# Masked attention over 4096 nodes: scores turned from keys on partitions to queries on partitions, with a running maximum

## The chip, the cores and the metric

One Trainium2 chip, one program on its 8 cores. Each core computes 512 of the 4096 output rows from the whole of x and its own 512 rows of the adjacency matrix; the cores don't talk to each other. The metric is the device time in microseconds (us) of the slowest core.

## What is computed

The reference, cut to what matters (x is 4096 by 512, adj 4096 by 4096 with zeros and ones, most of them zero):

```python
h = maximum(layernorm(x), 0.0)
q = h @ W_q.T + b_q
k = h @ W_k.T + b_k
v = h @ W_v.T + b_v
z = (q @ k.T) / sqrt(512)
z = z * adj
z = where(z == 0.0, -10000.0, z)
out = x + relu(softmax(z, axis=1) @ v)
```

## The kernel before

Both kernels rewrite the algebra in the same way. With M = W_q.T W_k, the scores of a core's own 512 queries against any node t are (h_own M) h_t, plus a term that depends on the query alone. So a core first forms M (`product_m`, L498, in f32), then `g`, the product of M and its own first four tiles of h (L535, 48 matmuls), and then needs only h of the 32 tiles of 128 nodes, as keys and as values. W_v is applied at the end, to the 512 averaged rows (L570). Each f32 quantity that enters a large product is split in two f16 parts, high and low, and a product is three f16 matmuls: high by high, low by high, high by low (`HI_LO`).

The kernel before puts the keys on partitions. For each tile t of 128 nodes, in this order:

- DVE takes the statistics (`row_stats` L728) and, for four tiles at a time, the reciprocal root in 12 small operations (`root_op`, L739 to L756). ACT normalises (L581) and writes the high part of h (L586); GpSimd (POOL) writes the low part (`low_h` L359).
- TensorE (PE) transposes both f16 parts, 8 transposes of 128 by 128 a tile (`turn` L449), and ACT copies them out (L592).
- `score` (L466): 12 matmuls of 128x512 give z of 128 keys by 512 queries in one PSUM bank. Two tiles make a pair, held in a slot of 128x1024 f32. Of the even tile DVE makes the evacuation, with the bias added (L775), and the product with adj (L778); of the odd one ACT makes the evacuation (L614) and GpSimd both other steps (L370, L372).
- DVE turns a pair's zeros into the mask and negates (L784), and keeps a running minimum (L798). The maximum over the keys runs across partitions, so it is only known after half of the keys (8 pairs, a GROUP), by a reduction over partitions on GpSimd (`find_floor` L376). Only then can the half be lowered by it (L817), put through exp (ACT, L620), split (ACT L626, DVE L824) and used: `weigh` (L485), 24 matmuls of 128x512 a pair, with the values h stationary and the weights p moving, into four banks of 128 columns of h by 512 queries. GpSimd and DVE also add up the weights (L385, L833).
- The first half's result is faded by exp of the difference of the two maxima and added. Then the 60 matmuls of L570 with W_v, the division and the residual (L1051, L1054), and the stores.

Each engine works through its own list of instructions in order; semaphores join them. PE's list is: warm-up, M, four turns, g, then for s in 0..31 `score(s)`, `turn(s + 4)` and, from s = 21 on, every second step one `weigh`; then the rest of the weighs, and L570. SyncE (SP) issues all loads and stores in a written order.

Of the kernel before, what the change touches and what calls it, by code (L numbers as in the profile page):

```python
# [11 lines left out]
LARGEST = bass.bass_isa.ReduceOp.max  # L12
TOTAL = bass.bass_isa.ReduceOp.add
# [11 lines left out]
PAIRS = TILES // 2  # L25
GROUP = PAIRS // 2
X_BUFS = 3
ADJ_BUFS = 2
SLOTS = 11
LAG = 2  # L30
TURN_AHEAD = 4
NORM_AHEAD = 6
STATS_AHEAD = 12
ROOT_AHEAD = 10
ROOT_STEP = 4
ROOT_OPS = 12
# [3 lines left out]
TINY = 1e-30  # L40
MAGIC = float(0x5F3759DF)
# [3 lines left out]
G_SCALE = 2.0 ** -14  # L45
O_SCALE = 2.0 ** -25
WV_SCALE = 2.0 ** 15
DVE_TILES = (2, 3)
LOG_P_SCALE = 9.70406052783923
WARM_UPS = 8  # L50
WV_SPLIT_AT = PAIRS - 2
HI_LO = ((0, 0), (1, 0), (0, 1))


def adj_preln_attention(nc, x, adj_t, wq, bq, wk, bk, wv_t, bv, out):

    ctx = ExitStack()  # L60
    with ctx:
# [9 lines left out]
        h_rows = sb("h_rows", [P, TILES, 2, DIM], F16)  # L71
        slots = sb("slots", [P, SLOTS, 2, ROWS], F32)
        hT = sb("hT", [P, 2, KC, QUAD * P], F16)
        g_pair = sb("g_pair", [P, 2, KC, ROWS], F16)
        bias_all = sb("bias_all", [P, ROWS], F32)
        p_hi = [sb(f"p_hi{u}", [P, 2, ROWS], F16) for u in range(2)]
        p_lo = [sb(f"p_lo{u}", [P, 2, ROWS], F16) for u in range(2)]
        x_buf = [sb(f"x_buf{u}", [P, QUAD, DIM], F32) for u in range(X_BUFS)]
        adj_buf = [sb(f"adj_buf{u}", [P, QUAD, ROWS], F32) for u in range(ADJ_BUFS)]
        wv_all = sb("wv_all", [P, KC, DIM], F32)  # L80
        bv_all = sb("bv_all", [P, DIM], F32)
        run_min = sb("run_min", [P, 2, ROWS], F32)
        acc = [sb(f"acc{u}", [P, 2, ROWS], F32) for u in range(2)]
        half_max = sb("half_max", [P, ROWS], F32)
        floor_all = [sb(f"floor_all{u}", [P, ROWS], F32) for u in range(2)]
        ident = sb("ident", [P, P], F32)
        ident_half = sb("ident_half", [P, P], F16)
        ones = sb("ones", [P, P], F32)
        zeros = sb("zeros", [P, P], F32)
        log_p = sb("log_p", [P, 1], F32)  # L90
# [3 lines left out]
        b_term = sb("b_term", [P, 1], F32)  # L94
        b_square = sb("b_square", [P, KC], F32)
        u_dot = sb("u_dot", [P, QT], F32)
        g_shift = sb("g_shift", [P, KC], F32)
        squares = sb("squares", [P, 2, KC + 1], F32)
        scalar_part = sb("scalar_part", [P, 3], F32)
        scalar_total = sb("scalar_total", [P, 3], F32)  # L100
# [4 lines left out]
        up_inv = sb("up_inv", [P, 1], F32)  # L105
        kappa = sb("kappa", [P, 1], F32)
        stats = sb("stats", [P, QUAD, 6], F32)
        mean_var = sb("mean_var", [P, QUAD, 2], F32)
        var_eps = sb("var_eps", [P, QUAD], F32)
        newton = sb("newton", [P, QUAD], F32)  # L110
        rstd = sb("rstd", [P, TILES], F32)
        shift = sb("shift", [P, TILES], F32)
# [9 lines left out]
        def in_slots(first, count):  # L122
            return slots[:, first:first + count, :, :].rearrange("p s t n -> p (s t n)")


        g_all = in_slots(0, 2).rearrange("p (k n) -> p k n", k=KC)
        w_square = in_slots(0, 4).rearrange("p (j k n) -> p j k n", j=2, k=KC)
        wq_all = in_slots(4, 2).rearrange("p (k n) -> p k n", k=KC)
        wk_all = in_slots(6, 2).rearrange("p (k n) -> p k n", k=KC)
        m_pair = in_slots(8, 3).bitcast(F16)[:, 0:2 * KC * DIM].rearrange("p (s k n) -> p s k n", s=2, k=KC)  # L130
        u_product = in_slots(2, 2).rearrange("p (t n) -> p t n", t=QT)
        w_part, u_part = acc[0][:, 0, :], acc[0][:, 1, :]
        u_row, u_diag = acc[1][:, 0, :], acc[1][:, 1, :]

        fade = half_max

        o_sum, o_rows, x_rows = x_buf[0], x_buf[1], x_buf[2]

        wv_square = adj_buf[0]
        wv_pair, o_pair = [b[:, :, :].rearrange("p t n -> p (t n)").bitcast(F16)  # L140
                           .rearrange("p (s k n) -> p s k n", s=2, k=KC) for b in adj_buf]
        sum_rows = run_min[:, 0, :]
        sum_all = run_min[:, 1, :]

        turn_bank = [pb(f"turn_bank{u}", [P, 2, KC, P], F16) for u in range(2)]
        z_bank = [pb(f"z_bank{u}", [P, ROWS]) for u in range(2)]
        o_bank = [pb(f"o_bank{d}", [P, ROWS]) for d in range(KC)]
        m_bank = g_bank = o_bank
        bias_bank = z_bank[0]
        third_bank = z_bank[0][:, :].bitcast(F16).rearrange("p (s k n) -> p s k n", s=2, k=KC)  # L150
        w_bank = z_bank[1][:, 0:KC]
        sums_bank = z_bank[1][:, 0:QT]
        late_bank = [b[:, :, :, :].rearrange("p s k n -> p (s k n)").bitcast(F32) for b in turn_bank]
        wv_norm_bank = late_bank[1][:, 0:1]

        whole, left, right = slice(0, DIM), slice(0, DIM // 2), slice(DIM // 2, DIM)
        parts = [(t, whole) for t in range(QT - 1)] + [(QT - 1, left), (QT - 1, right)]
        y_bank = [z_bank[0], z_bank[1], late_bank[0], late_bank[1], o_bank[0]]
# [3 lines left out]
        b_loaded = [sem(f"b_loaded{j}") for j in range(2)]  # L162
        wv_loaded = sem("wv_loaded")
        bv_loaded = sem("bv_loaded")
        x_first_loaded = [sem(f"x_first_loaded{t}") for t in range(QUAD)]
        x_loaded = [sem(f"x_loaded{u}") for u in range(X_BUFS)]
        x_back = sem("x_back")
        adj_loaded = [sem(f"adj_loaded{u}") for u in range(ADJ_BUFS)]
        stored = [sem(f"stored{n}") for n in range(len(parts))]
        zeros_ready = sem("zeros_ready")  # L170
        ones_ready = sem("ones_ready")
        ident_zero = sem("ident_zero")
        ident_ready = sem("ident_ready")
        log_ready = sem("log_ready")
        ident_half_ready = sem("ident_half_ready")
        w_part_ready = sem("w_part_ready")
        u_part_ready = sem("u_part_ready")
        b_product_ready = sem("b_product_ready")
        b_part_ready = sem("b_part_ready")
        edge_ready = sem("edge_ready")  # L180
        scalar_total_ready = sem("scalar_total_ready")
        b_term_ready = sem("b_term_ready")
# [3 lines left out]
        g_shift_ready = sem("g_shift_ready")  # L186
        u_row_ready = sem("u_row_ready")
        u_product_ready = sem("u_product_ready")
        u_dot_ready = sem("u_dot_ready")
        u_diag_ready = sem("u_diag_ready")  # L190
        bias_ready = sem("bias_ready")
        bias_copied = sem("bias_copied")
        squared = sem("squared")
        square_sum_ready = sem("square_sum_ready")
        scale_seq = sem("scale_seq")
        up_inv_ready = sem("up_inv_ready")
        scale_ready = sem("scale_ready")
        kappa_ready = sem("kappa_ready")
        g_ready = sem("g_ready")
        g_copied = sem("g_copied")  # L200
        g_hi_ready = sem("g_hi_ready")
        g_lo_ready = sem("g_lo_ready")
        stats_ready = sem("stats_ready")
        aggregated = sem("aggregated")
        root_seq = sem("root_seq")
        rstd_ready = sem("rstd_ready")
        normed = sem("normed")
        dve_seq = sem("dve_seq")
        dve_split = sem("dve_split")
        dve_hT_ready = sem("dve_hT_ready")  # L210
        h_hi_ready = sem("h_hi_ready")
        h_lo_ready = sem("h_lo_ready")
        turned = sem("turned")
        hT_ready = sem("hT_ready")
# [43 lines left out]
        def slot(i):  # L258
            return slots[:, i % SLOTS, :, :]

# [826 lines left out]
```

## Time and profile before

| what | value |
|---|---|
| time, median of 3 runs | 292.65 us (292.62 to 306.93) |
| span of the profiled execution, slowest core | 290.8 us |
| spans of the 8 cores | 286.4 to 290.8 us |
| busy in the span: PE, DVE, ACT, GpSimd | 254.6, 234.3, 141.8, 142.2 us |
| mean granted TensorE clock | 0.862 on core 0, 0.933 on core 7 |
| loaded and stored by a core | 22.5 MB |

The profiled execution's own time is its span of 290.8 us and 1.85 us around it, if it is put beside the median. Busy time of PE includes matmuls that were slowed by the granted clock and their overlap in the pipeline, so that a PE at 20 of 20 us is not one at its peak. A mean duration is that of one instruction from its start to its end, longer for matmuls than the step from one to the next.

### The profile page before, as it was taken

The page shows a single profiled execution, that of the slowest core. Times are in us where ns is not written, and L with a number is a line of the kernel's source. Part 1 is how long each engine was busy: PE and PEld are TensorE (multiplying, and loading weights), DVE is VectorE, ACT ScalarE, POOL GpSimd, SP SyncE. Part 2 cuts the span into 40 slices and gives each one's busy share as a digit, 9 for nine tenths or more (in the row PEclk, how much of TensorE's full clock was granted, in tenths as well). Part 3 has the DMA queues.
Part 4 walks back from the last instruction along what each step waited for, and adds up shares of the span by engine and source line. Part 5 has one row for each costly group of instructions (what it writes and reads, how often), then busy time and mean ns, then how long its engine had stood idle before and what let it go on. Part 6 is the DMA issues. An engine that isn't in the chain of part 4 may idle for free.

```text
span 290.8 us, 3435 instructions; the slowest of 8 cores (286.4 to 290.8 us)
## 1 busy us (share of the span) xinstructions
PE 254.6 (88%) x1200; PEld 121.2 (42%) x1200; DVE 234.3 (81%) x337; ACT 141.8 (49%) x203; POOL 142.2 (49%) x93
## 2 busy tenths in 40 slices
PE   8990599999996988969569999999977998899994
PEld 6340344445542433524223545544433443344543
DVE  1667079587999999999189399999998779987855
ACT  4505368677493580946715838323320684346200
POOL 1040631376678194552391998994691189300000
PEclk9886588888886886877886899999997999999998
DMA  3899530014244425040004008000000000000004
GB/s 114 223 352 286 215 143 5 0 17 178 96 146 144 145 81 197 14 144 0 0 2 144 0 14 277 2 2 0 0 0 0 2 0 0 0 2 0 0 3 144
DMA packets 5729, 22.51 MB, mean 77 GB/s; under 512 B 848, under 2 KB 1104, under 8 KB 3664
## 3 DMA queue, kind: packets, MB, share of 16 engines
q1 hardware_dynamic: 5712, 22.29, 23.3%
q8 instruction: 10, 0.16, 0.3%
q14 instruction: 7, 0.06, 0.1%
HBM read 21.24 MB, written 1.05 MB: 77 GB/s over the span
## 4 chain that ended last, share of the span: by engine, by line
PE 46%; DVE 26%; issue 12%; POOL 5%; ACT 4%; DMA 4%; SPq 2%; DVEq 0%; POOLq 0%; ACTq 0%
PE o_bank L485 20%; PE z_bank L466 15%; PE o_bank L535 4%; DMA x_buf<-x 4%; DVE newton L749 4%; DVE stats L728 4%; DVE newton L751 3%; DVE p_lo L824 2%; DVE run_min L798 2%; PE turn_bank L449 2%; DVE slots L775 2%; DVE rstd L754 2%; PE z_bank L570 2%; DVE slots L817 2%; DVE slots L784 1%
## 5 line engine op out<-in xcount | busy, mean ns | idle before, releaser
L466 PE MATMUL z_bank<-g_pair,hT 128*128 128x512 f16 x384 | 105.0, 433 | 7.4 <-DVE slots L775 7.4
L485 PE MATMUL o_bank<-p_hi,h_rows 128*128 128x512 f16 x256 | 69.0, 394 | 0.0
L466 PEld LDWEIGHTS z_bank<-g_pair,hT 128*128 128x128 f16 x384 | 40.3, 108 | 58.7 <-issue 39.9
L359 POOL TENSOR_TENSOR h_rows<-x_buf,h_rows 128x512 f16<-128x512 f32 x30 | 39.6, 1330 | 45.9 <-ACT h_rows L586 32.5
L485 PE MATMUL o_bank<-p_lo,h_rows 128*128 128x512 f16 x128 | 40.0, 396 | 9.3 <-DVE p_lo L824 9.3
L592 ACT COPY hT<-turn_bank 128x1024 f16<-128x1024 f16 x30 | 30.2, 1007 | 25.7 <-PE turn_bank L449 25.5
L370 POOL TENSOR_TENSOR slots<-slots,bias_all 128x512 f32<-128x512 f32 x16 | 26.4, 1651 | 27.5 <-ACT slots L614 27.5
L581 ACT ACTIVATE x_buf<-x_buf,shift,rstd 128x512 f32<-128x512 f32 x30 | 24.5, 816 | 30.3 <-DVE shift L756 30.3
L485 PEld LDWEIGHTS o_bank<-p_hi,h_rows 128*128 128x128 f16 x256 | 25.7, 102 | 31.3 <-issue 6.0
L620 ACT ACTIVATE slots<-slots,log_p 128x1024 f32<-128x1024 f32 x16 | 18.4, 1148 | 41.6 <-DVE slots L817 41.6
L824 DVE TENSOR_TENSOR p_lo<-slots,p_hi 128x1024 f16<-128x1024 f32 x16 | 32.7, 2044 | 5.3 <-ACT p_hi L626 3.0
L449 PE MATMUL turn_bank<-ident_half,h_rows 128*128 128x128 f16 x248 | 22.2, 242 | 13.8 <-POOL h_rows L359 13.8
L372 POOL TENSOR_TENSOR slots<-slots,adj_buf 128x512 f32<-128x512 f32 x16 | 29.2, 1825 | 1.3
L449 PEld LDWEIGHTS turn_bank<-ident_half,h_rows 128*128 128x128 f16 x248 | 18.9, 110 | 25.3 <-POOL h_rows L359 17.3
L817 DVE TENSOR_TENSOR slots<-slots,floor_all 128x1024 f32<-128x1024 f32 x16 | 27.9, 1745 | 1.9 <-POOL floor_all L376 1.9
L784 DVE SCALAR_TENSOR_TENSOR slots<-slots 128x1024 f32<-128x1024 f32 x16 | 22.6, 1410 | 7.5 <-POOL slots L372 7.5
L485 PEld LDWEIGHTS o_bank<-p_lo,h_rows 128*128 128x128 f16 x128 | 12.5, 101 | 26.8 <-DVE p_lo L824 11.8
L385 POOL TENSOR_TENSOR acc<-acc,slots 128x1024 f32<-128x1024 f32 x6 | 19.0, 3166 | 7.5 <-ACT slots L620 7.5
L728 DVE BATCH_NORM_STATS2 stats<-x_buf 128x6 f32<-128x512 f32 x32 | 20.2, 681 | 2.5 <-DMA x_buf<-x 2.5
L626 ACT CAST p_hi<-slots 128x1024 f16<-128x1024 f32 x16 | 16.7, 1045 | 9.6 <-PE o_bank L485 9.3
L798 DVE TENSOR_TENSOR run_min<-run_min,slots 128x1024 f32<-128x1024 f32 x12 | 19.4, 1616 | 0.2
L498 PE MATMUL o_bank<-slots 128*128 128x512 f32 x32 | 18.1, 711 | 1.1 <-DMA slots<-wq 1.1
(115 smaller groups left out, 271.9 us busy)
## 6 DMA issues: line engine op xcount, KB each, us to landing
x_buf<-x SPq DMA_DIRECT2D x8, 1024.0 KB, 6.3
adj_buf<-adj_t SPq DMA_DIRECT2D x8, 1024.0 KB, 5.4
slots<-wk SPq DMA_DIRECT2D x4, 256.0 KB, 6.5
slots<-wq SPq DMA_DIRECT2D x4, 256.0 KB, 6.9
x_buf<-x SPq DMA_DIRECT2D x4, 256.0 KB, 11.0
wv_all<-wv_t SPq DMA_DIRECT2D x1, 1024.0 KB, 22.0
out<-x_buf SPq DMA_DIRECT2D x3, 256.0 KB, 2.7
bv_all<-bv SPq DMA_DIRECT2D x1, 256.0 KB, 22.0
```

The lines of the kernel that those rows point to most:

```text
L359: gp.tensor_tensor(h_rows[:, t, 1, :], x_tile(t), h_rows[:, t, 0, :], ALU.subtract).then_inc(h_lo_ready, 1)
L370: gp.tensor_tensor(half, half, bias_all[:, :], ALU.add).then_inc(biased_odd, 1)
L372: gp.tensor_tensor(half, half, adj_buf[g % ADJ_BUFS][:, t % QUAD, :], ALU.mult).then_inc(weighed_odd, 1)
L449: mm = pe.transpose(turned_in(t)[:, half, k, :], h_rows[:, t, half, k * P:(k + 1) * P], ident_half[:, :])
L466: mm = pe.matmul(bank, hT[:, a, k, block(t)], g_pair[:, b, k, :], start=(k == 0 and m == 0), stop=(k == KC - 1 and m == 2))
L485: mm = pe.matmul(o_bank[d][:, :], h_rows[:, 2 * i + j, a, d * P:(d + 1) * P], w[:, j, :], start=(i == first and j == 0 and m == 0), stop=( ...
L592: sc.copy(hT[:, :, :, block(t)], turned_in(t)).then_inc(hT_ready, 1)
L728: v.bn_stats(stats[:, t % QUAD, :], x_tile(t)).then_inc(stats_ready, 1)
L784: v.scalar_tensor_tensor(out=slot(i), in0=slot(i), scalar=0.0, in1=slot(i), op0=ALU.is_equal, op1=ALU.subtract).then_inc(negated, 1)
L798: v.tensor_tensor(run_min[:, :, :], run_min[:, :, :], slot(i), ALU.min).then_inc(min_seen, 1)
L817: v.tensor_tensor(slot(i), slot(i), floor_all[u][:, :].unsqueeze(1).to_broadcast([P, 2, ROWS]), ALU.add).then_inc(lowered, 1)
L824: v.tensor_tensor(p_lo[i % 2][:, :, :], slot(i), p_hi[i % 2][:, :, :], ALU.subtract).then_inc(p_lo_ready, 1)
```

## The change

The attention part is written anew, with the queries on partitions:

- A unit is 128 own queries by 1024 keys (8 tiles), 16 units, ordered by group of keys: all four query tiles against keys 0 to 1023, then the next 1024. `score(n, half)` is 12 matmuls with g stationary and the transposed h moving, `weigh(n, half)` 12 matmuls with the transposed weights stationary and h moving, 24 and 24 a unit.
- The maximum now runs along the free axis: `evacuate` adds the bias and multiplies by adj in one DVE operation out of PSUM, `find_mask` and `find_max` make mask and row maximum in one operation each over 128x1024, carrying the maximum over from the unit of the same queries before. ACT's exp takes the maximum as its bias and gives the sum of the weights with it. A result is faded and added unit by unit (`add_o`).
- The weights come out as queries by keys and are transposed on PE as f32, 8 transposes a unit (`turn_p`), then split out of PSUM by ACT (`high_p`) and DVE (`low_p`).
- h is kept as 32-bit words with the high f16 in the upper and the low f16 in the lower half. One f32 transpose moves both, 4 a tile (`turn`), and the matmuls read every second f16 as moving operand. ACT copies 128x512 f32.
- GpSimd only makes the constants. Its `low_h`, sums, products and reductions over partitions are gone or are DVE's (`low_h`) and PE's (two products with ones).
- x stays in SBUF whole, adj has 4 buffers, and the loads of W and of the first x tiles are interleaved.

The diff, cut to its core (loops over halves and names that the prediction uses):

```diff
-            def score(t):
+            def turn(t):
+                pe.wait_ge(h_lo_ready, t + 1)
...
+                for k in range(KC):
+                    mm = pe.transpose(to[:, k, :], h_all[:, t, k * P:(k + 1) * P], ident[:, :])
+                mm.then_inc(turned, 1)
+            def score(n, half):
+                k_group, c, i = n // QT, n % QT, 2 * n + half
+                if i >= Z_BANKS:
+                    pe.wait_ge(evacuated, i - Z_BANKS + 1)
...
+                        mm = pe.matmul(z_bank[i % Z_BANKS][:, :], g_pair[:, b, k, c * P:(c + 1) * P],
+                                       hT_pair[:, k_group % 2, half, k, :, (HI, LO)[a]],
+                                       start=(k == 0 and m == 0), stop=(k == KC - 1 and m == 2))
+            def turn_p(n):
+                pe.wait_ge(p_ready, n + 1)
...
+                        mm = pe.transpose(pt_bank[half][:, j * P:(j + 1) * P], s_buf[n % S_BUFS][:, col:col + P], ident[:, :])
+            def weigh(n, half):
+                pe.wait_ge(p_lo_ready, 2 * n + half + 1)
...
+                        mm = pe.matmul(o_bank[n % 2][:, :], pT[n % 2][:, b, j, :],
+                                       h_pair[:, GROUP_TILES * k_group + j, :, (HI, LO)[a]],
...
+            for n in range(UNITS):
+                turns = TURNS.get(n, ())
+                score(n, 0)
+                if turns:
+                    turn(turns[0])
+                if n == UNITS - 1:
+                    turn_o(0)
+                score(n, 1)
+                if n >= 1:
+                    turn_p(n - 1)
+                if len(turns) == 3:
+                    turn(turns[1])
...
+                if n >= 2:
+                    weigh(n - 2, 0)
+                if turns:
+                    turn(turns[-1])
+                if n >= 2:
+                    weigh(n - 2, 1)
+            project(0)
+            turn_p(UNITS - 1)
+            turn_o(1)
+            weigh(UNITS - 2, 0)
+            weigh(UNITS - 2, 1)
+            project(1)
+            weigh(UNITS - 1, 0)
+            turn_o(2)
+            weigh(UNITS - 1, 1)
+            project(2)
+            turn_o(3)
+            project(3)
+            project(4)
...
+            # ACT, before the units
+            rectify(4)
+            high_h(4)
+            for c in range(KC):
+                high_g(c)
+                if c < KC - 1:
+                    rectify(5 + c)
+                    high_h(5 + c)
...
+            # DVE
+            def evacuate(n, half):
+                v.scalar_tensor_tensor(out=s_buf[n % S_BUFS][:, cols], in0=z_bank[i % Z_BANKS][:, :],
+                                       scalar=q_bias[:, n % QT:n % QT + 1], in1=adj_buf[n % ADJ_BUFS][:, cols],
+                                       op0=ALU.add, op1=ALU.mult).then_inc(evacuated, 1)
+            def find_mask(n):
+                v.tensor_scalar(mask[:, :], s_buf[n % S_BUFS][:, :], 0.0, masked_z[:, 0:1], ALU.is_equal, ALU.mult
+                                ).then_inc(mask_ready, 1)
+            def find_max(n):
+                v.tensor_tensor_reduce(out=s, in0=s, in1=mask[:, :], scale=1.0,
+                                       scalar=LOWEST if n < QT else z_max[:, n - QT:n - QT + 1],
+                                       op0=ALU.add, op1=ALU.max, accum_out=z_max[:, n:n + 1]).then_inc(max_ready, 1)
...
+            for n in range(UNITS):
+                evacuate(n, 0)
+                for t in STATS_IN.get(n, ()):
+                    row_stats(t)
+                if n in ROOTS_IN:
+                    roots(ROOTS_IN[n])
+                if n >= 3:
+                    add_o(n - 3)
+                evacuate(n, 1)
+                if ahead:
+                    low_h(ahead[0])
+                find_mask(n)
+                find_max(n)
+                find_exp_bias(n)
+                if n >= 1:
+                    low_p(n - 1, 0)
+                    low_p(n - 1, 1)
+                for t in ahead[1:]:
+                    low_h(t)
```

`STATS_IN` gives units 0 to 3 four tiles each and units 4 to 7 two; `ROOTS_IN` puts a batch of four roots in units 0 and 1 and one of eight in units 3 and 7; `TURNS` gives PE three tiles to turn in units 1 and 2 and two in units 3 to 11, and DVE and ACT prepare them a unit ahead.

## Rows read from the trace of the kernel before

**Rows 1.** The page's busy times, shares of the span and counts.

```profile
PE 254.6 (88%) x1200; PEld 121.2 (42%) x1200; DVE 234.3 (81%) x337; ACT 141.8 (49%) x203; POOL 142.2 (49%) x93
```

**Rows 2.** The chain that ended last, shares of the span by engine.

```profile
PE 46%; DVE 26%; issue 12%; POOL 5%; ACT 4%; DMA 4%; SPq 2%; DVEq 0%; POOLq 0%; ACTq 0%
```

**Rows 3.** Stretches of core 0: length; busy (count) PE, PEld, DVE, ACT, POOL; clock, DMA.

```profile
60.00:80.00 20.00, 20.00 (x108) 9.83 (x107) 17.29 (x32) 12.70 (x18) 14.99 (x11) 0.81 0.30 106
100.00:120.00 20.00, 17.47 (x90) 8.29 (x88) 19.66 (x36) 11.82 (x17) 11.60 (x9) 0.76 0.31 106
180.00:200.00 20.00, 20.00 (x107) 9.51 (x105) 19.86 (x12) 7.63 (x9) 16.03 (x7) 1.00 0.04 17
```

**Rows 4.** Core 4, two of the same stretches.

```profile
60.00:80.00 20.00, 17.30 (x116) 9.15 (x114) 19.59 (x37) 12.98 (x18) 11.92 (x10) 1.00 0.47 157
180.00:200.00 20.00, 20.00 (x106) 9.43 (x104) 19.86 (x13) 7.38 (x8) 13.57 (x7) 1.00 0.00 1
```

**Rows 5.** DVE and POOL in order of time in the score phase: start, length.

```profile
83.77 1.23 DVE L749 TENSOR_TENSOR newton<-rstd 128x4 f32<-128x4 f32 x1
...
85.05 2.20 POOL L372 TENSOR_TENSOR slots<-slots,adj_buf 128x512 f32<-128x512 f32 x1
```

**Rows 6.** The chain in order of time: scores, weights and turns at the two clocks.

```profile
52.47 3.15 PE z_bank L466 x12
55.62 0.53 PE turn_bank L449 x8
...
188.90 0.45 PE turn_bank L449 x8
189.34 5.18 PE o_bank L485 x24
194.53 5.18 PE z_bank L466 x24
...
274.68 0.79 PE z_bank L555 x8
```

**Rows 7.** The f32 warm-ups, of 128 columns, at the lower clock: busy, mean ns.

```profile
L492 PE MATMUL o_bank<-zeros 128*128 128x128 f32 x16 | 3.8, 431 | 1.0 <-POOL zeros L387 1.0
```

**Rows 8.** DVE groups that the new operations are priced by.

```profile
L795 DVE TENSOR_TENSOR run_min<-slots 128x1024 f32<-128x1024 f32 x2 | 2.4, 1219 | 0.0
L830 DVE TENSOR_TENSOR acc<-slots 128x1024 f32<-128x1024 f32 x1 | 2.3, 2291 | 0.0
L938 DVE SCALAR_TENSOR_TENSOR slots<-o_bank,up,slots 128x512 f16<-128x512 f32 x4 | 2.9, 744 | 0.5 <-ACT slots L601 0.5
L852 DVE TENSOR_SCALAR x_buf<-x_buf 128x512 f32<-128x512 f32 x2 | 0.9, 426 | 0.1
```

**Rows 9.** DVE in order of time: statistics and roots of four tiles, POOL idle.

```profile
40.51 2.48 DVE L728 BATCH_NORM_STATS2 stats<-x_buf 128x6 f32<-128x512 f32 x4
...
45.47 0.16 DVE L756 SCALAR_TENSOR_TENSOR shift<-mean_var,rstd 128x4 f32<-128x4 f32 x1
```

**Rows 10.** ACT groups.

```profile
L581 ACT ACTIVATE x_buf<-x_buf,shift,rstd 128x512 f32<-128x512 f32 x30 | 24.5, 816 | 30.3 <-DVE shift L756 30.3
L586 ACT CAST h_rows<-x_buf 128x512 f16<-128x512 f32 x30 | 18.5, 618 | 0.9
L620 ACT ACTIVATE slots<-slots,log_p 128x1024 f32<-128x1024 f32 x16 | 18.4, 1148 | 41.6 <-DVE slots L817 41.6
```

**Rows 11.** The chain from the first x tile to the end of g.

```profile
6.18 11.15 DMA x_buf<-x
...
24.89 6.53 issue
31.42 2.27 POOL h_rows L359 x2
...
38.81 9.45 PE o_bank L535 x36
```

**Rows 12.** PE's last products: start, length.

```profile
286.02 1.15 PE L570 MATMUL o_bank<-adj_buf 128*128 128x256 f16 x9
```

More of the change, by code:

```diff
@@ L490, in _ @@
-            pe.wait_ge(zeros_ready, 1)
-            for _ in range(WARM_UPS):
-                pe.matmul(m_bank[0][:, 0:P], zeros[:, :], zeros[:, :], start=True, stop=True)
             def product_m(e, d):
@@ L504, in _ @@
+            pe.wait_ge(zeros_ready, 1)
+            for _ in range(WARM_UPS):
+                pe.matmul(m_bank[0][:, 0:P], zeros[:, :], zeros[:, :], start=True, stop=True)
+            for e in range(KC - 1):
                 for d in range(KC):
                     product_m(e, d)
+            product_m(KC - 1, 0)
+            product_m(KC - 1, 1)
             pe.wait_ge(ones_ready, 1)
+            pe.wait_ge(square_sum_ready, 2)
+            pe.wait_ge(b_part_ready, 1)
+            pe.matmul(total_bank, ones[:, :], scalar_part[:, :], start=True, stop=True).then_inc(total_ready, 1)
@@ L508, in _ @@
+            product_m(KC - 1, 2)
+            product_m(KC - 1, 3)
+            pe.wait_ge(u_part_ready, KC)
+            pe.matmul(u_bank[:, :], ones[:, :], u_part, start=True, stop=True).then_inc(u_row_ready, 1)
+            pe.wait_ge(ident_ready, 1)
+            turn(0)
+            turn(1)
+            turn(2)
+            turn(3)
             pe.wait_ge(w_part_ready, KC)
@@ L599, in high_m @@
+                sc.copy(hT[:, buf, half, :, cols], turned_in(t)).then_inc(hT_ready, 1)
             def high_m(k):
@@ new lines, in high_p, with high_o @@
+            def high_p(n, half):
+                act.wait_ge(p_turned, 2 * n + half + 1)
+                if n >= 2:
+                    act.wait_ge(weighed, n - 1)
+                sc.copy(pT[n % 2][:, 0, QUAD * half:QUAD * half + QUAD, :], columns(pt_bank[half])).then_inc(p_hi_ready, 1)
+            def high_o(c):
+                act.wait_ge(o_turned, c + 1)
+                if c >= 2:
+                    act.wait_ge(y_ready, c - 1)
+                sc.activation(o_pair[c % 2][:, 0, :, :], ht_bank[:, :, :], ACT.Copy, scale=O_SCALE).then_inc(o_hi_ready, 1)
@@ L708, in _ @@
                                       ).then_inc(wv_hi_ready, 1)
-            for d in range(KC):
-                act.wait_ge(o_ready, d + 1)
-                sc.activation(o_pair[:, 0, d, :], o_sum[:, d, :], ACT.Copy, scale=O_SCALE).then_inc(o_hi_ready, 1)
+                if n == UNITS - 1:
+                    high_o(0)
+                exp(n)
+                if n >= QT:
+                    find_fade(n)
+            high_p(UNITS - 1, 0)
+            high_p(UNITS - 1, 1)
+            high_o(1)
+            high_o(2)
+            high_o(3)
         @block_ctx.vector
@@ new lines, in add_o @@
+            def add_o(n):
+                c = n % QT
+                dve.wait_ge(weighed, n + 1)
+                if n < QT:
+                    if n == 0:
+                        dve.wait_ge(g_ready, KC)
+                    v.tensor_copy(o_sum[:, c, :], o_bank[n % 2][:, :]).then_inc(o_added, 1)
+                else:
+                    dve.wait_ge(fade_ready, n - QT + 1)
+                    dve.wait_ge(o_added, n - QT + 1)
+                    v.scalar_tensor_tensor(out=o_sum[:, c, :], in0=o_sum[:, c, :], scalar=fade[:, n:n + 1],
+                                           in1=o_bank[n % 2][:, :], op0=ALU.mult, op1=ALU.add).then_inc(o_added, 1)
@@ L957, in _ @@
+            for c in range(QT):
+                dot_u(c)
+            dve.wait_ge(u_dot_ready, QT)
+            v.tensor_scalar(q_bias[:, :], u_dot[:, :], up_u[:, 0:1], b_term[:, 0:1], ALU.mult, ALU.add
+                            ).then_inc(q_bias_ready, 1)
+            for t in range(QUAD, 2 * QUAD):
+                row_stats(t)
+            roots(1)
+            dve.wait_ge(g_shift_ready, 1)
             low_g(0)
-            quad_stats(2)
+            low_h(4)
             low_g(1)
-            dve.wait_ge(bias_ready, 1)
```

1144 lines of the change are left out of this document (470 added, 674 removed).

## The prediction

> **What bounds the kernel now.** I read the busy times first. PE is at 254.6 us of 290.8 and DVE at 234.3 [rows 1], which looks like a TensorE kernel; but the chain that ended last is only 46% PE, and 26% DVE and 12% issue [rows 2]. So the stretches come next. From 180 to 200 us PE is busy all 20 us at a granted clock of 1.00 (the 2.4 GHz level): there PE is the bound. From 100 to 120 us PE has 17.5 and DVE 19.7 of 20, and on core 4, at clock 1.00, PE has 17.3 and DVE 19.6 already from 60 to 80 us [rows 3, 4]. There DVE is the bound, and the order of time says why: an operation on 4 columns (L749) takes 1.23 us beside a GpSimd product of 2.20 us [rows 5]; with GpSimd idle a whole batch of 12 such operations, with its four aggregations, ends 2.73 us after the statistics, at 45.63 [rows 9]. The two engines hold each other up, and PE waits behind them. The weighing of the first half can't begin before all its keys are scored, so the later part has the rest of PE's work.
>
> What PE must do at clock 1.00: 24 matmuls of 512 columns take 5.18 us, with the scores as with the weights, so 0.216 us each, and 8 f16 transposes 0.45 us [rows 6]. At 0.81 twelve take 3.15 and eight transposes 0.53. The 768 large matmuls are 165.9 us at clock 1.00; the rest of the span is where a gain can lie.
>
> **The change, PE.** The 384 score and 384 weight matmuls stay: 16 units of 48, 10.4 us a unit. Their new stride (every second f16 of the moving operand) stands in no row. The only products whose moving elements are 4 bytes apart are the f32 ones: 16 instructions of 128 columns took 3.8 us at the lower clock, 0.236 each [rows 7], about twice what 128 columns take at 1.2 GHz (128/1.2 = 107 ns). That can be two passes of an f32 value, or a read at half rate, so the bounds of the stride are 0 and a doubling. A gain is excluded: the columns are the same and none was late before. I take 0, as the f16 matmuls are the same instructions as the rows I price them by, and keep the doubling as a rival. The Trainium skill (SBUF — State Buffer, "Door 1: The DMA port swizzle") says that reads at a step run at full rate as long as a 16-byte line gets two hits or more; a step of 4 bytes has four, and by that rule the term is 0. No row here shows it.
>
> Transposes: before, 8 f16 a tile. Now f32, 4 a tile of h, 8 a unit for the weights, 16 for the result. From tile 8 on that is 96 + 128 + 16 = 240. The low bound is the f16 one, 0.45/8 = 0.056 us; the high bound is an f32 product of 128 columns, two instructions of 0.118 each at clock 1.00 (0.236 at half of it), so 0.236 us [rows 6, 7]. Between them stands what f32 stationary loads allow: 8 with a one-column product behind each took 0.79 us, 0.10 each [rows 6]. I take 0.10, the nearest row for an f32 load with one pass behind it: 24 us (13.5 to 56.6).
>
> **DVE and ACT.** A unit on DVE at prices without GpSimd [rows 8, 9]: two evacuations out of PSUM 2 x 0.744; mask over 1024, from 0.426 for 512 by its slope 0.69; maximum 1.22 (2.29 as upper bound, a row of its shape beside GpSimd); two scalars 0.35; two low parts of the weights 1.49; add_o 0.74: 6.0 us. With two `low_h` of 0.744 it is 7.5, with statistics (0.62 a tile) and roots in units 0, 1, 3 and 7 up to 12.9. PE's unit with two turns is 10.36 + 1.6 = 12.0 us, so after unit 3 DVE hides. ACT's unit, with two normalisations of 0.82 + 0.62, exp 1.15 and four copies of at most 0.7, is 6.8 us [rows 10]: hidden. GpSimd's 142 us fall away, and with them the small operations' waits. Loads: adj waits only for evacuation four units back; x quads 6 and 7 are queued on SP behind the adj loads of units 4 and 5, so behind the end of units 0 and 1, 35 us before their statistics. Hidden. The x rows for the residual are queued behind wv's split in unit 13, also early enough.
>
> **The start.** Before, g's products run to 52.5 us; they started at 38.81, held by a GpSimd `low_h` at 31.42, after 6.53 us of issue, though ACT had ended at 24.89 [rows 11]. That hold is gone: x is landed by 17.3, the four statistics and the roots end by 20.5 [rows 9, 11]; DVE then has `low_h` and the scale by 26.6, M's split and the four copies (4 x 0.744 + 2 x 0.7, each waiting for ACT) by 32. g: 48 matmuls, 12.6 us at the old pace (9.45 for 36), to 44.5. But `rectify(4)` stands ahead of `high_g(0)` on ACT and waits for the second roots, which DVE begins only after `dot_u` (3 us), the scalars and four statistics (2.48): 42.5. From there ACT has four `high_g` (1.3 each) and four tiles (1.44 each), 11 us, then `low_g(3)`, `low_h(7)` and `turn(7)`: the first score starts at 55, against 52.47 before [rows 6]. Bounds 51 and 58.
>
> **The sum.** Unit 0's DVE work begins at 57.6. Units 0 to 3 take DVE 11.2 + 12.7 + 9.2 + 12.9 = 46.0; the maximum of unit 3 is known 3.0 before their end, exp 1.15: `turn_p(3)` can run at 101.8. PE needs 42.4 for what stands ahead of it (units 0 to 3 and the scores of 4: 5.2 + 7.2 + 12.4 + 12.0 + 5.6), to 97.4, so it waits 4.4 us in all. Behind it are 14 weighs and 11 scores of 5.18 (129.5), 13 x 0.8 and 15 tiles x 0.4 of turns, 1.6 for the result's and 10.4 for the 60 W_v products: 157.9, to 259.7. The first and last turns of the result wait 1.5 and 1.4 us for add_o, and copy and split. After PE's last product come finish and store, 290.8 - 287.2 = 3.6 [rows 12]. 266.2. For the joints of 12 units I add 0.25 each, 3 us; that is my choice, as from 180 to 200 us PE lost nothing at its joints [rows 3]. The granted clock on core 0 was 0.81 while it only scored and 1.00 once it weighed [rows 3]; if it holds until 90 here, PE gets to `turn_p(3)` at 104: 2.2 more. 271.4 for the span, and 1.85 around it: **273 us**, 7% less.
>
> **The rivals.**
>
> 1. f32 transposes cost a whole f32 product, 0.236 us. Of the 240, 60 come before `turn_p(3)`, 8.2 us of which 4.4 hide; 180 behind it cost 24.5: 273 + 28 = 301. This is the slower side: PE is the bound in my sum, so nothing hides them. It decides from about 0.19 us each on, where the gain of 19.7 us is eaten. For it: only whole f32 products are in the trace. Against it: a transpose is a copy through the array, and the f16 ones stood exactly at 128 columns.
> 2. The clock stays at 0.81 on the slowest core all the way. Core 0 had it from 60 to 80, and core 4 didn't [rows 3, 4]; before, such a core could hide it behind DVE, now it can't: 55 + 42.4/0.81 + 157.9/0.81 + 9.5 + 1.85 = 314. Against it: from 180 on both cores have 1.00 with PE at 20 of 20. The Trainium skill (TensorE: Matmul & The Clock Gate, Part 1) says to budget 13/16 of the clock for dense matmuls on all cores of a die; the row from 180 to 200 disagrees, core 0's from 60 to 80 agrees. Weights that are nearly all zero may be what differs; in the new kernel scores and weights alternate, so a clock between the two, and a time between 273 and 314, is part of this case.
> 3. The stride halves the moving read: 768 x 0.216 more, most of it on the path, about 430. It decides from 26 ns a matmul on.
> 4. A later start (58), and `find_max` at 2.29, which adds 4.3 us in the first four units and puts unit 7 over PE's: 283 to 295.
>
> **How the numbers follow.** Forecast 47%, with 264 (transposes at 0.056) to 284 as its own range; rival 4 12%, rival 1 17%, rival 2 15%, rival 3 9%. What a measurement of this kernel can tell is 2%: 286.8 and 298.5 are the bounds. Faster: the forecast, half of rival 4, and the cheap ends of 1: 0.54. Slower: two thirds of 1, nearly all of 2, and 3: 0.30. Same 0.16. The range runs from 264 to 306; rival 3 and the upper half of 2 stay out, 17%.
>
> **What would show it.** f32 transposes in fours at 0.4 us; 24 score and 24 weigh matmuls at 5.2 each with clock 1.00; the first score at 51 to 58; DVE busy nearly all of units 0, 1 and 3, and 60% from unit 12 on; no small DVE operation over 0.3 us; PE's idle time after unit 4 under 10 us. If twelve scores take much more than 2.6 us at clock 1.00, the stride costs; if PE idles in each unit, an order of work that I held for hidden isn't, and the prediction is wrong.

## The result and the profile after

The new kernel takes 296.52 us (median of 5), the old one 292.62 beside it: ratio 1.0142, interval 1.0121 to 1.0164, so 1.4% slower where I forecast 7% faster. That is clear of the noise, and less than the 2% that the prediction calls a difference. Executions in which one die ran behind the other are left out of all ratios; where only some cores had the lower clock, the text says so and reads the others. I call a core limited where it has the long stretch of 0.81 that is shown below (its mean clock is then under 0.90). In all five executions of the new kernel the slowest cores were limited, so 296.5 is its time with the limit.

The page of the slowest core, its first part and two lines of the second:

```profile
span 294.6 us, 3470 instructions; the slowest of 8 cores (293.2 to 294.6 us)
...
PE 272.8 (93%) x1210; PEld 135.5 (46%) x1210; DVE 177.8 (60%) x410; ACT 123.5 (42%) x216; POOL 1.0 (0%) x8
...
PE   7887994797899999999999999999999999799993
...
PEclk9886887576888888888888899999999999999999
```

and its chain by engine:

```profile
PE 80%; DVE 7%; ACT 4%; issue 4%; DMA 3%; SPq 1%; DVEq 0%
```

Against [rows 1, 2] the change did what it says: VectorE went from 234.3 to 177.8 us, GpSimd is gone, and the chain is 80% PE instead of 46%. But PE itself grew by 18 us, and the last line of digits says why. Stretches of core 6 (columns as in [rows 3]):

```profile
50.00:60.00 10.00, 6.52 (x21) 3.23 (x22) 2.79 (x4) 4.93 (x9) 0.00 (x0) 0.52 0.00 1
60.00:80.00 20.00, 17.08 (x70) 8.09 (x69) 17.74 (x55) 12.02 (x18) 0.00 (x0) 0.76 0.23 80
100.00:120.00 20.00, 20.00 (x88) 9.73 (x86) 14.88 (x32) 10.55 (x17) 0.00 (x0) 0.81 0.15 52
160.00:180.00 20.00, 20.00 (x92) 9.74 (x91) 12.81 (x24) 11.68 (x20) 0.00 (x0) 0.88 0.16 54
180.00:200.00 20.00, 20.00 (x105) 10.39 (x104) 10.88 (x19) 9.80 (x17) 0.00 (x0) 1.00 0.11 31
```

PE is busy all the time from 80 to 240 us, but at 0.81 of its clock until 172 to 174, on all eight cores of this execution: 88 matmuls (transposes counted with them) in 20 us instead of 105. Finer stretches show the two edges, and below them those of the kernel before on core 0:

```profile
10.00:12.00 2.00, 2.00 (x5) 0.80 (x4) 0.00 (x0) 0.00 (x0) 0.00 (x0) 0.81 0.86 270
...
170.00:172.00 2.00, 2.00 (x9) 0.78 (x8) 0.34 (x1) 1.43 (x2) 0.00 (x0) 0.81 0.00 0
172.00:174.00 2.00, 2.00 (x14) 1.45 (x13) 1.49 (x3) 1.00 (x2) 0.00 (x0) 0.94 0.00 0
174.00:176.00 2.00, 2.00 (x11) 0.87 (x10) 1.93 (x4) 0.08 (x1) 0.00 (x0) 1.00 0.77 260
```

```profile
10.00:12.00 2.00, 2.00 (x4) 0.91 (x5) 2.00 (x4) 2.00 (x7) 0.00 (x0) 0.81 1.04 240
160.00:166.00 6.00, 6.00 (x37) 3.08 (x36) 2.25 (x2) 4.68 (x7) 5.92 (x4) 0.81 0.00 0
170.00:172.00 2.00, 2.00 (x11) 0.89 (x10) 1.97 (x2) 0.00 (x0) 2.00 (x2) 1.00 0.00 0
```

So the same limit, from 10 to 170 us, was in the old kernel too, on cores 0 and 1 of that execution. It begins while both kernels run the f32 products of M. It ends while neither changes its work, the new kernel in its round of scores, turns and weighs and the old one among its weighs, which had begun on core 0 at 147.94 (start, length):

```profile
147.94 1.22 PE L485 MATMUL o_bank<-p_hi,h_rows 128*128 128x512 f16 x4
...
167.54 1.23 PE L485 MATMUL o_bank<-p_hi,h_rows 128*128 128x512 f16 x4
...
170.56 1.03 PE L485 MATMUL o_bank<-p_hi,h_rows 128*128 128x512 f16 x4
```

The chain in order of time, core 6, answers to [rows 6]:

```profile
55.45 4.73 PE z_bank L359 x12
...
92.13 3.15 PE z_bank L359 x12
...
113.66 1.05 PE pt_bank L371 x8
...
222.44 0.87 PE pt_bank L371 x8
223.43 5.44 PE o_bank L381 x24
228.87 5.42 PE z_bank L359 x24
...
266.27 2.59 PE z_bank L408 x12
```

The first score is at 55, as forecast, but at a clock of 0.5, as PE had little to do from 45 to 55. An f32 transpose is 0.87 / 8 = 0.109 us at clock 1.00 and 0.131 at 0.81. Twelve matmuls at 0.81 are 3.15, as before; but 24 at 1.00 are 5.42 or 5.44, not 5.18, while the W_v products, whose operand has no step, still take 0.216 each (2.59 / 12). VectorE, whose busiest groups follow, now waits for the scores 60.8 us:

```profile
L698 DVE SCALAR_TENSOR_TENSOR h_all<-r_buf,rstd,h_all 128x512 f16<-128x512 f32 x32 | 25.1, 799 | 11.0 <-ACT h_all L517 11.0
L724 DVE SCALAR_TENSOR_TENSOR s_buf<-z_bank,q_bias,adj_buf 128x512 f32<-128x512 f32 x32 | 24.0, 750 | 60.8 <-PE z_bank L359 60.8
L738 DVE CUSTOM_DVE_ANT_0 s_buf<-s_buf,mask,z_max 128x1024 f32<-128x1024 f32 x12 | 15.4, 1285 | 0.4
```

### The profile page after: what moved, and what is told of

Same layout as the page of the kernel before. It is cut to its first block, busy times and chain, and to the rows that moved or that the text cites. A ratio compares the mean times of both kernels' runs of the same rounds, so it can differ in the third digit from the quotient of the medians.

```text
span 294.6 us, 3470 instructions; the slowest of 8 cores (293.2 to 294.6 us)
## 1 busy us (share of the span) xinstructions
PE 272.8 (93%) x1210; PEld 135.5 (46%) x1210; DVE 177.8 (60%) x410; ACT 123.5 (42%) x216; POOL 1.0 (0%) x8
## 4 chain that ended last, share of the span: by engine, by line
PE 80%; DVE 7%; ACT 4%; issue 4%; DMA 3%; SPq 1%; DVEq 0%
PE o_bank L381 31%; PE z_bank L359 31%; PE pt_bank L371 5%; PE ht_bank L345 5%; DMA hT<-wq 3%; PE z_bank L408 3%; PE z_bank L328 2%; DVE stats L665 2%; ACT r_buf L509 1%; PE pt_bank L408 1%; PE pt_bank L328 1%; DVE s_buf L710 1%; ACT mask L540 1%; DVE o_sum L703 1%; PE ht_bank L394 1%
## 5 line engine op out<-in xcount | busy, mean ns | idle before, releaser
L359 PE MATMUL z_bank<-hT,g_pair 128*128 128x512 f16 x384 | 102.1, 422 | 0.0
L381 PE MATMUL o_bank<-h_all,pT 128*128 128x512 f16 x384 | 96.5, 404 | 0.0
L359 PEld LDWEIGHTS z_bank<-hT,g_pair 128*128 128x128 f16 x384 | 39.7, 103 | 54.1 <-issue 32.9
L724 DVE SCALAR_TENSOR_TENSOR s_buf<-z_bank,q_bias,adj_buf 128x512 f32<-128x512 f32 x32 | 24.0, 750 | 60.8 <-PE z_bank L359 60.8
L381 PEld LDWEIGHTS o_bank<-h_all,pT 128*128 128x128 f16 x384 | 38.3, 100 | 46.8 <-issue 18.8
L509 ACT ACTIVATE r_buf<-h_all,neg_mean 128x512 f32<-128x512 f32 x30 | 21.6, 719 | 33.6 <-DVE neg_mean L690 33.6
L698 DVE SCALAR_TENSOR_TENSOR h_all<-r_buf,rstd,h_all 128x512 f16<-128x512 f32 x32 | 25.1, 799 | 11.0 <-ACT h_all L517 11.0
L517 ACT ACTIVATE h_all<-r_buf,rstd 128x512 f16<-128x512 f32 x32 | 27.6, 868 | 1.0
L754 DVE TENSOR_TENSOR pT<-pt_bank,pT 128x512 f16<-128x512 f32 x32 | 20.5, 680 | 2.9 <-ACT pT L558 2.9
L665 DVE BATCH_NORM_STATS2 stats<-h_all 128x6 f32<-128x512 f32 x32 | 20.2, 684 | 3.2 <-DMA h_all<-x 3.2
```

The source lines that it names most:

```text
L359: mm = pe.matmul(z_bank[i % Z_BANKS][:, :], g_pair[:, b, k, c * P:(c + 1) * P], hT_pair[:, k_group % 2, half, k, :, (HI, LO)[a]], start=(k ...
L381: mm = pe.matmul(o_bank[n % 2][:, :], pT[n % 2][:, b, j, :], h_pair[:, GROUP_TILES * k_group + j, :, (HI, LO)[a]], start=(j == 0 and m == ...
L509: sc.activation(r_buf[t % R_BUFS][:, :], h_all[:, t, :], ACT.Relu, bias=neg_mean[:, t:t + 1]).then_inc(r_ready, 1)
L517: sc.activation(h_pair[:, t, :, HI], r_buf[t % R_BUFS][:, :], ACT.Copy, scale=rstd[:, t:t + 1]).then_inc(h_hi_ready, 1)
L665: v.bn_stats(stats[:, t, :], h_all[:, t, :]).then_inc(stats_ready, 1)
L698: v.scalar_tensor_tensor(out=h_pair[:, t, :, LO], in0=r_buf[t % R_BUFS][:, :], scalar=rstd[:, t:t + 1], in1=h_pair[:, t, :, HI], op0=ALU.m ...
```

## The experiments

**Does M's stage bring the limit?** The f32 products of M run where it begins. Two runs take their work away, one by data (their stationary operand is a tile of zeros), one by number (4 of the 16 are left, so 12 fall away; the 48 in the second expectation is a slip).

```
-    pe.matmul(m_bank[d][:, :], wq_all[:, e, d * P:(d + 1) * P], wk_all[:, e, :], ...)
+    pe.matmul(m_bank[d][:, :], zeros[:, :], wk_all[:, e, :], ...)
```

> Left out: the product M = W_q^T W_k; its stationary operand is a tile of zeros, so M is 0 and g is only the shift. Instructions, their order and shapes are those of the kernel after. Theory (the limit of the granted clock came with the f32 products of M and cost the new kernel about 20 us): the clock is 1.00 on all cores from the first dense stretch on, twelve score matmuls take 2.7 us instead of 3.15, turn_p(3) stands near 104 instead of 113.7, and the time is 273 to 279 us. Rival (the limit comes with how dense TensorE's work is, whatever its data): 0.81 from about 12 to 171 us again and 294 to 297 us.

```
-            for e in range(KC - 1):
-                for d in range(KC):
-                    product_m(e, d)
             product_m(KC - 1, 0)        # with start=True
```

> Left out: three quarters of the products of M (only the last row group of the weights is multiplied), so 48 f32 products fewer ahead of g. If the f32 stage brings the limit of the granted clock: no 0.81 or a later start of it, and 275 to 285 us. If dense work of any kind brings it: 0.81 begins later, with the g products or the scores near 35 to 60, lasts some 160 us as before and ends near 200, so the time is that of the kernel after within 3 us (293 to 297), as M's products end before the rows are ready.

283.8 and 284.3 us; against the kernel before 0.9674 (0.9641 to 0.9707) and 0.9692 (0.9666 to 0.9718). The first one has g without live data as well; in the second g and the scores are live, g's products start no earlier than in the kernel after (33.5 against 32.8 us), and its PE line from 100 us on is full at clock 1.00:

```profile
100.00:120.00 20.00, 20.00 (x102) 10.13 (x101) 15.26 (x27) 13.02 (x22) 0.00 (x0) 1.00 0.16 53
```

So dense scoring and weighing of live data for 200 us did not bring the limit in any of its four executions, and without it the kernel is faster than the old one. My first theory, 273 to 279, overrated it: 12 to 13 us, not 20.

**How much of M, and when?** Half of M (8 of the 16 products), and all of it held until its last rows have landed:

```
-            for e in range(KC - 1):
+            for e in (0,):
```

> The kernel after with 8 of the 16 f32 products of M (the first and the last row group), half of the sum for M left out. Four of them gave no limit, sixteen did. If the stretch of f32 products at 5 to 12 us counts: no limit, 283 to 285. If their number over the first 25 us counts: some or all cores at 0.81 from a later time on, and 288 to 297.

```
+            pe.wait_ge(wk_loaded[KC - 1], 16)
+            pe.wait_ge(wq_loaded[KC - 1], 16)
             for e in range(KC - 1):
```

> The kernel after with all 16 f32 products of M held until the last row group of both weights has landed, near 15 us; nothing is left out. Theory (the limit comes with the f32 products and lasts some 160 us from there): no 0.81 until about 20 us, its end near 180 to 185 instead of 171, M's end 3 to 6 us later, and 299 to 303 us. Rival (limit tied to the time since the launch): 0.81 ends at 171 as before, 297 to 300.

Half of M: 297.5 us. The cores of the profiled execution are the best single piece of evidence, one program at two clocks:

```profile
core 0: 280.3 us, clock 0.957
core 1: 280.0 us, clock 0.950
core 2: 293.7 us, clock 0.873
core 3: 294.1 us, clock 0.869
core 4: 295.4 us, clock 0.866
core 5: 294.5 us, clock 0.865
core 6: 279.3 us, clock 0.963
core 7: 279.1 us, clock 0.957
```

Four limited cores are 13 to 16 us behind the four others (in two executions of the kernel after the limited ones are 10 to 16 us behind 2 and 4 others at 279 to 283 us), and they come in pairs (0 and 1, 2 and 3, ...), as in every execution of every run here. The late M: 306.2 us, ratio 1.0438 (1.0392 to 1.0484), more than the 299 to 303 that I expected, as g is late too (its unlimited cores took 284 to 288 us). One to four pairs were limited in its executions; a limited core of the profiled one, first where the limit begins, then where it ends:

```profile
24.00:26.00 2.00, 2.00 (x6) 0.85 (x5) 1.57 (x4) 1.40 (x2) 0.00 (x0) 1.00 0.98 326
26.00:28.00 2.00, 2.00 (x6) 0.84 (x5) 0.00 (x0) 0.00 (x0) 0.00 (x0) 0.84 1.02 320
28.00:30.00 2.00, 2.00 (x5) 0.81 (x4) 0.00 (x0) 0.00 (x0) 0.00 (x0) 0.81 1.01 326
...
160.00:180.00 20.00, 20.00 (x88) 9.75 (x86) 12.33 (x37) 8.63 (x14) 0.00 (x0) 0.81 0.09 28
180.00:185.00 5.00, 5.00 (x27) 2.95 (x25) 4.61 (x9) 1.11 (x2) 0.00 (x0) 0.81 0.35 105
185.00:190.00 5.00, 5.00 (x23) 2.08 (x21) 1.23 (x3) 3.45 (x6) 0.00 (x0) 0.93 0.01 3
190.00:195.00 5.00, 5.00 (x31) 2.91 (x29) 2.54 (x4) 2.78 (x5) 0.00 (x0) 1.00 0.00 0
```

M's first product now starts near 19 us, 13 later. The limit begins between 26 and 28 instead of at 10, and it ends at about 187 instead of 172 to 174. So it isn't tied to the time since launch but comes with the first dense stretch, lasts some 160 us in either kernel and in this run, and ends by itself while PE stays full.

**Can it be kept away with all of the computation?** Two small products of zeros behind each of the first 14 f32 products, in time that PE had spare; and M from f16 words, made as the kernel makes h.

```
+                if e < KC - 1 or d < 2:
+                    for _ in range(2):
+                        pe.matmul(ht_bank[:, 0, :], zeros[:, :], zeros[:, :], start=True, stop=True)
```

> The kernel after with two small products of zeros behind each of the first 14 f32 products of M, 28 in all, of 128 columns each; nothing is left out. They fill time in which TensorE waits, so M should end within 1 us of where it did. Theory A (what brings the limit is f32 products in close sequence): the clock stays at 1.00 and the time is 283 to 285. Theory B (it is their number, or the work before 30 us altogether): 0.81 until 171 us or later, 296 to 298.

```
+                pe.wait_ge(w_lo_ready, 2 * e + 2)
+                for m, (a, b) in enumerate(HI_LO):
+                    mm = pe.matmul(m_bank[d][:, :], w_split[:, 0, a, e, d * P:(d + 1) * P],
+                                   w_split[:, 1, b, e, :], ...)
```

> The kernel after with M from f16 words: ScalarE and VectorE split each row group of both weights into a high and a low part (16 operations in time that was idle), and TensorE makes 48 f16 products in place of 16 f32 ones; nothing is left out. Theory (the limit needs the live f32 products; f16 ones as dense as the scores don't bring it): clock 1.00 on all cores in all runs, 282 to 285 us. Rival (any live work on all 8 cores over the first 30 us brings it): 0.81 until about 171 us on some or all cores, 294 to 298.

With the zeros 282.8 us, ratio 0.9644 (0.9604 to 0.9685), in the three of five executions that had no limited core. The clock line of its page against that of the kernel after, with M's 16 products all there:

```profile
PEclk9999999588899999999999999999999999999999
```

M ends 1.6 us later (28.7 us instead of 27.0), and g starts 0.7 later. In the two other executions one or two pairs of cores were limited all the same (spans of 295 to 299 us, the others at 278 to 280). From f16 words: 284.1 to 285.4 in three executions without a limited core, and 298.5 in a fourth with four limited ones. So neither cure is safe, and the f32 form isn't what is needed: both theories of that run are half right. Counted over all executions, with the runs that follow below:

| the kernel after, with | chip | limited cores |
|---|---|---|
| nothing changed | not on record | 34 of 40 |
| no step of two f16 | 14 | 60 of 80 |
| first order of the start | 14 | 28 of 32 |
| a quarter of M; M of zeros | 14 | 0 of 32; 0 of 32 |
| M from f16 words: alone; with the second order of the start; with hT flat too | 14 | 4 of 32; 6 of 48; 8 of 48 |
| second order of the start | 0 | 30 of 32 |
| half of M | 0 | 20 of 32 |
| products of zeros | 0 | 6 of 40 |
| M held back | 1 | 22 of 40 |
| products of zeros and the second order of the start | 1 | 10 of 48 |
| products of zeros and no step of two f16 | 1 | 24 of 48 |

Lighter or thinner work in the first 25 us makes the limit rarer: on each chip the runs with it have the smaller share. It doesn't decide alone: the last run of the table has the start of the run with zeros, and had limited cores in all six executions.

**What did it cost the kernel before?** The same short M in the old kernel:

> The kernel before with 4 of its 16 f32 products of M; three quarters of the sum for M are left out. Theory (the f32 products bring the limit of the granted clock there too, and VectorE hides it): no 0.81 on any core, yet a gain of only 3 to 5 us: 288 to 290. Rival (the limit costs the kernel before as much as the new one): 278 to 281. If the limit has nothing to do with M here: 292.7 and some cores at 0.81 until about 170 us.

290.4 us, ratio 0.9896 (0.9833 to 0.9958), with no long stretch of 0.81 in the profiled execution; one pair was limited in two of the three others. It is 2 to 3 us, a little less than the 3 to 5 of the theory, where the new kernel gets 12 from the same edit. The old kernel's own executions say the same: in 40 of them the cores with the limit took 289.6 us in the median and the others 287.0. That is the main point of the case: there PE was at 17.5 of 20 us [rows 3], and most of its slowness was hidden behind VectorE.

**The start.** Two orders of the work ahead of the first score; the first moves the statistics of tiles 4 to 7 and their roots ahead of `dot_u`, the second also rectifies on VectorE, copies g out at once and sets the first score between two turns.

```
+            for t in range(QUAD, 2 * QUAD):
+                row_stats(t)
+            roots(1)
             for c in range(QT):
                 dot_u(c)
```

> The statistics of tiles 4 to 7 and the second roots stand ahead of dot_u on VectorE, and the rectified tiles have 8 buffers, so rectify(4) no longer waits for dot_u. If the late start and the cold clock behind it cost: first score at 51 to 52 instead of 55.3, TensorE idle 6 us instead of 10 between g and it, and 291 to 293 us. If it is the clock limit alone that holds the time: as its end stays at 171 us, a gain of 3 us ahead of it comes through in full too, but nothing more; if something else than the statistics holds the first score (the eight normalised tiles on ScalarE), nothing moves, 296.

```
-            rectify(4)                      # ScalarE
-            high_h(4)
             act.wait_ge(g_shift_ready, 1)
...
+            rectify(4)                      # VectorE, behind roots(1)
+            rectify(5)
...
             turn(5)
+            score(0, 0)
             turn(6)
```

> The kernel after with another order at the start: VectorE rectifies tiles 4 to 7 and takes their statistics while it waits for the first turns, g is copied out as it is ready, and the first score goes between turn(5) and turn(6). All of the computation is there. Theory (the late start and the clock of 0.5 behind it cost 7 us of the 23 that my prediction was short): first score at 47.5 to 49 instead of 55.3, and 288 to 290 us with the 0.81 stretch as before. Rival (VectorE's units take the place of the start as the bound): under 3 us gained, 293 to 295.

The first gave 294.4 (292.9 to 295.6), some 2 us of the 3.5 to 5.5 that it meant; no interval is on record for it. In its trace g's second half waits for `dot_u`, so its products moved from 39.1 to 43.3 us, and the first score came at 54.7. The second gave 289.0, ratio 0.9885 (0.9845 to 0.9925): 7.5 us, all of it by the first score, with the 0.81 stretch unchanged:

```profile
47.59 3.17 PE z_bank L359 x12
```

At 47.59 instead of 55.45, and at 3.17 us instead of 4.73, as PE had no gap ahead of it.

**The step of two f16.** First with the limit, then without, and last with all of the computation: the copy out of PSUM sets the halves apart (its "run before" is the one with M from f16 words and the second order of the start, told below).

```
-                       hT_pair[:, k_group % 2, half, k, :, (HI, LO)[a]],
+                       hT_flat[:, k_group % 2, half, k, (HI, LO)[a] * HALF:(HI, LO)[a] * HALF + HALF],
```

> Changed: the moving operands of the score and weight products are read without a step (the halves of the words are not kept apart), so the data are not those of the reference; count, shape and order of the instructions are the same. Theory (a step of two f16 costs 0.010 us a matmul at a clock of 1.00 and nothing at 0.81): 24 matmuls take 5.18 us instead of 5.42 from 171 us on, twelve stay at 3.15 before it, and the time falls by 3 to 4.5 us, to 292 to 293.5. Rival (the step costs nothing and the longer row is a gap at another place): 296, unchanged.

> The products of zeros as before, and the moving operands of the score and weight products read without a step (so the halves of the words are not kept apart, and the data are not those of the reference). Theory (0.010 us for each of 768 matmuls at a clock of 1.00, most of them on the path): 5 to 7.5 us under the 282.8 of the kernel with the fill alone, so 275.5 to 278. Rival (the step costs as little as over the 0.81 stretch): 282 to 283.

> As the run before, and the copies of the turned tiles out of PSUM write high and low halves apart, so the score and g products read their moving operand without a step; the copy handles 1024 f16 instead of 512 f32; nothing is left out. Theory (0.010 us for each of the 384 scores): 2.5 to 4 us under the run before. Rival (the copies grow from 0.59 to over 1 us, and in the first units, where TensorE waits for them, take back as much): within 1 us of the run before.

292.7 us with the limit, ratio to the old kernel 0.9996 (0.9970 to 1.0022) where the new one has 1.0142: 4 us. The second run has no time without the limit: in all six executions one to three pairs were limited, and it took 293.2 to 300.4 us. Its cores that weren't limited took 270.9 to 273.1 us against 277.4 to 281.0 with the step: 7 us. The chain at clock 1.00 has 24 in 5.18 again:

```profile
197.76 5.18 PE z_bank L365 x24
...
203.93 5.20 PE o_bank L387 x24
```

With the halves apart in hT only, and the two edits below, 274.9 to 275.7 in three executions without a limited core (295 to 301 in three more), against 276.9 to 278.0: 2.1 us of the 3.8 that 384 scores would give. The copy took back part of it:

```profile
L552 ACT COPY hT<-ht_bank 128x1024 f16<-128x1024 f16 x28 | 28.3, 1012 | 36.4 <-PE ht_bank L358 36.4
```

It takes 1012 ns instead of 586, and PE waits 7.9 us for the copies of turned tiles, against 4.6 in the run with M from f16 words and the same start.

**Together.** The order of the start with the products of zeros, and with M from f16 words:

> Both edits at once: the other order at the start and two small products of zeros behind each of the first 14 f32 products of M; the whole computation is there. Theory (the two losses are separate: 13.7 us by the clock, 7.5 by the start): clock 1.00 but for the first gaps, first score near 48, and 275 to 277 us, so 5.5 to 6% under the kernel before. Rival (the denser start brings the limit back): 0.81 until about 171 us and 288 to 290. Second rival (with the clock at 1.00 VectorE is late in the first four units, so an early start is worth less): 278 to 281.

> M from f16 words and the other order at the start; nothing is left out. Theory: first score at 47 to 50, clock 1.00 on all cores in every run (with products of zeros between the f32 ones some pairs of cores were still limited), 273 to 276 us. Rival (the 16 splits delay M or the statistics): first score at 50 to 52, 277 to 279. Second rival (the limit comes back in a denser start): 288.

The first: 273.6 to 274.3 us in three executions, ratio 0.9355 (0.9323 to 0.9387) for these, with limited pairs and 288 to 289 in three more; the median of all six is 281.4. The two gains add up: 296.5 - 13.7 - 7.5 = 275.3. The second: 276.9 to 278.0 in five, ratio 0.948 (0.944 to 0.952), and 309.9 in a sixth with six limited cores; its first score is at 50.1, as the splits hold M. Both beat both kernels whenever the clock is granted, and the first one also when it isn't (289.1 at most, against 292.6). The old kernel with products of zeros has no result: in it VectorE reads, at that time, the PSUM bank that they were written to.

## Why the prediction was wrong

The step that failed is that of the clock: "0.81 while it only scored and 1.00 once it weighed [rows 3]; if it holds until 90 here", 2.2 us. I tied the end of the limit to what the kernel did then, from stretches of 20 us on one core, and the trace that I had says otherwise: core 0 weighed from 147.94 on, its weighs at 167.54 still took 1.23 us for four, and only those at 170.56 took 1.03. The limit holds until 170 in the old kernel and until 172 to 174 in the new one, which weighs from 85 on, and the trace after has it on all cores, not on the slowest alone. It costs 13.7 us (296.5 against 282.8 with the zeros), 11.5 more than the term. Rival 2 named the mechanism and said that a time between 273 and 314 belongs to it; but it had 15% and gave 314, because it too knew only "all the way".

The second term is the step of the moving operand, taken as 0 between bounds of 0 and a doubling: 0.010 us a matmul at clock 1.00 and none at 0.81, 7 us in all without the limit and 4 with it. By the Trainium skill (SBUF — State Buffer, "Door 1: The DMA port swizzle") two hits on a 16-byte line are enough for full bandwidth, and a step of four bytes has four. The row of 5.42 us beside 5.18 disagrees by 4.6%, and the rows at 3.15 agree. The rival of a halved read was far off.

The rest, read on a core of the run with zeros, which has clock 1.00 like my sum: its `turn_p(3)` is at 108.6 us where I had 101.8. Of these 6.8 us, 1.0 is the later start, some 3 the clock of 0.5 to 0.9 on the first products behind the gaps, 1.7 the step (14 blocks of 12), and 1 the dearer transposes. PE did wait the 4.4 us that I had, but in units 0 and 1 and not before `turn_p(3)`. Behind it 50 blocks add 6.0 for the step and 180 transposes at 0.109 add 1.6, against the 3 us of joints that I added and PE didn't lose, and the 2.2 for a clock that this core didn't lack: 273.2 + 6.8 + 6.0 + 1.6 - 3 - 2.2 = 282.4, against 282.8 measured. The limit makes 296.5 of it.

Right were: PE as the bound with VectorE and ScalarE hidden from unit 4 on; the old waits and small operations gone; the start at 55 (55.2) and that it is held by `rectify(4)` behind the second roots (predicted 42.5, 41.95 in the trace); scores and weights at one price, if a higher one; transposes near the 0.10 that I took, so rival 1 fell (0.109 against 0.236); `find_max` near 1.22 (1.29 and 0.08 for the read of its result), and with it rival 4. The start being right didn't make it cheap: 7.5 us lay in an order that I took as given. One sum of the prediction is off: two thirds of rival 1, nearly all of rival 2 and rival 3 make a chance of some 0.33 for a slower kernel, not 0.30.

The Trainium skill (TensorE: Matmul & The Clock Gate, Part 1) budgets 13/16 of the clock where all cores run dense matmuls, for as long as the load lasts, and says that zeroed inputs run unthrottled. Its level (0.81) agrees with the runs here, and so does the run with zeros as M's stationary operand (283.8 us, no core limited). Its duration doesn't: PE stays at 20 of 20 us and gets 1.00 from 174 on, and with a short M no core had the stretch of 0.81.

What stays open: why it comes in pairs of cores, and what decides in which executions. The amount of live work before 30 us moves the odds, but no run here separates amount, form and data further, nor says why the run with zeros and no step was limited more often than the two others with zeros.

## What to carry to other kernels

When a change moves the bound from VectorE to TensorE, price TensorE at the clock that the slowest core had, until the time at which it got the full one, even if that slowness cost the old kernel almost nothing (2 to 3 us there, 13.7 here). Look at the granted clock of every core in fine stretches, and before you tie a change of it to a change of work, look for the same work on its other side. Light work, or work with gaps filled by zeros, in the first dense stretch made the limit rarer here; it didn't remove it, so count the limited cores of several executions.

## What the runs showed of the hardware

- A limit of 0.81 that starts at 10 us and ends at 170 to 174 in two different kernels, and runs from 26 to 28 until about 187 where the dense work starts 13 us later, with PE full on both sides of its end.
- It comes to pairs of cores (0 and 1, 2 and 3, ...), in no execution to one core of a pair; 13 to 16 us lie between limited and other cores in the execution shown.
- Products of zeros between f32 products make it rarer (6 of 40 cores against 34 of 40) at the price of 0.7 us at the start of g, but 24 of 48 cores were limited with them in the run without the step.
- A moving operand of every second f16: 0.226 against 0.216 us for 512 columns at clock 1.00, no difference at 0.81.
- An f32 transpose of 128 by 128 takes 0.109 us at clock 1.00, half of the 0.22 of an f32 product of that size (two of the products of zeros, four instructions, took 0.45 us on core 7 of the run with zeros alone, from 11.76 to 12.21 us). The warm-ups of [rows 7] took twice as long, though the clock column reads 1.00 over them.
- ScalarE scaling 512 f32 a row into f16 takes 868 ns where it writes with a step of two (L517) and 721 without a step (L625 of the kernel after). A copy of 1024 f16 out of PSUM takes 1012, against 586 for 512 f32.
